# Expert choice moved behind the low parts of heads 6 and 7, first norm's statistics before the counts, five clearings issued earlier, a separate z for the last batch

## The edit

Seven things are altered in stage 2. (1) VectorE's choice of experts, spread over steps 7 to 10, is done in steps 8 and 9, each part behind the low part of that step's turned probabilities, so that the choice ends a step earlier. (2) The squares of z move from VectorE's step 4 to ScalarE's step 5. (3) The statistics of the first norm move from step 8 to behind the steps, in front of the counts; the counting products stand in front of the first q product; GpSimd ranks and scatters in front of the first norm. (4) v product 6 moves from step 10 to between q and k. (5) The last 64 columns of the heads of q and k are ordered so that two neighbouring products' parts leave PSUM in one instruction. (6) ScalarE issues five of the eight slot clearings before its first piece of stage 2, and the other three and that of the output rows in steps 3, 5, 7 and 9 of the first turn. (7) The last batch has a z buffer of its own and so does not wait until the batch before has been scattered, and its norm's scale is worked out before that scatter. The core of the diff (the rest renames buffers, or reorders the weight columns and the turn before the first):

```diff
@@ -37,6 +37,7 @@
 KEYS = 128
+EARLY_CLEARS = 5
 REST = 42
@@ -77,14 +78,13 @@
                 uses += y[0:1] if s == 9 else []
-                uses += [v[s - 4]] if s >= 4 and leads else []
-            uses += q[0:1] if leads else []
-            uses += routing[2:] if follows else []
-            uses += q[1:] + k + v[7:] if leads else []
-            return uses + y[1:]
+                uses += [v[s - 4]] if 4 <= s < 10 and leads else []
+            if not leads:
+                return uses + routing[2:] + y[1:]
+            return uses + (routing[2:] if follows else []) + q + v[6:7] + k + v[7:] + y[1:]
         self.lists = {
-            "before": xt + v[:4] + q + k + v[4:],
+            "before": xt + v[:4] + q + v[4:5] + k + v[5:],
             "first": turn(False, True),
@@ -450,6 +460,14 @@
+        def tail_banks(part, kind, n):
+            begin = {"before": 0, "first": uses.size("before")}.get(part, uses.size("before") + uses.size("first"))
+            first = (begin + uses.lists[part].index((kind, n - 1))) % GB
+            assert first + 1 < GB
+            return ring_banks[:, first:first + 2, 2 * SP:2 * SP + S].rearrange("p k s -> p s k")
         def carried(eng, row, carrier):
@@ -823,14 +843,16 @@
                     rms_scale(i - 1)
+                if follows:
+                    rank(i - 1)
+                    if part == "last":
+                        ln2_scale(i)
+                    scatter(i - 1)
                 if two_follow:
                     ln1_start(i + 2)
                     step(rs_polish(0), carry=True)
                     for t in range(2):
                         ln1_apply(t)
-                if follows:
-                    rank(i - 1)
-                    scatter(i - 1)
                 return step.n
@@ -867,7 +889,6 @@
             step.turn(at)
-            ln2_scale(LAST)
             rms_scale(LAST)
@@ -955,13 +976,17 @@
                 src = use(part, i, (kind, n))
-                src = src[:, 0:3 * SP].rearrange("p (k s) -> p k s", k=3)
+                src = src[:, 0:2 * SP].rearrange("p (k s) -> p s k", k=2)
                 main, pair = (q_h[:, 0, :], q_h[:, 1, :]) if kind == "q" else (k_h, k_hl)
-                r = pair[:, 0:ROWS].rearrange("p (s j) -> p j s", j=HEADS)
-                pairs = main[:, 0:ROWS].rearrange("p (s j) -> p s j", j=HEADS)
-                nc.scalar.copy(pairs[:, :, 2 * n:2 * n + 2], src[:, 0:2, 0:S].rearrange("p k s -> p s k"))
-                nc.scalar.copy(r[0:64, 2 * n, :], src[0:64, 2, 0:S])
-                nc.scalar.copy(r[0:64, 2 * n + 1, :], src[64:128, 2, 0:S]).then_inc(ring_act, 1)
+                by_token = lambda t: t[:, 0:ROWS].rearrange("p (s j) -> p s j", j=HEADS)
+                last = nc.scalar.copy(by_token(main)[:, :, 2 * n:2 * n + 2], src[:, 0:S, :])
+                if n % 2:
+                    a.wait_ge(main_low, (0 if part == "before" else i * 4 + 4) + 2 * (kind == "k") + n // 2 + 1)
+                    ends = tail_banks(part, kind, n)
+                    for half in range(2):
+                        js = slice(2 * (n - 1) + 2 * half, 2 * (n - 1) + 2 * half + 2)
+                        last = nc.scalar.copy(by_token(pair)[0:64, :, js], ends[64 * half:64 * half + 64])
+                last.then_inc(ring_act, 1)
@@ -982,6 +1007,12 @@
+            def squares(b):
+                a.wait_ge(z_ready, b + 1)
+                for t in range(2):
+                    nc.scalar.activation(square[:, t, :], z_of(b)[:, t, 0:D], ACT.Square,
+                                         accum_out=rms[:, 0, t:t + 1]).then_inc(z_squares, 1)
@@ -1024,9 +1055,9 @@
                 for s in STEPS:
-                    if part == "first" and s - 2 < E:
-                        clear_slots(s - 2)
-                    if part == "first" and s == HEADS + 2:
+                    if part == "first" and s in (3, 5, 7):
+                        clear_slots(EARLY_CLEARS + (s - 3) // 2)
+                    if part == "first" and s == 9:
                         clear_out()
@@ -1040,29 +1071,38 @@
                         zt_evac(part, i, i - 1)
-                    if s >= 4 and leads:
+                        squares(i - 1)
+                    if 4 <= s < 10 and leads:
                         v_evac(i, part, i + 1, s - 4)
                 if leads:
-                    for kind in "qk":
-                        for n in range(4):
-                            qk_high(i, part, kind, n)
+                    for n in range(4):
+                        qk_high(i, part, "q", n)
+                    v_evac(i, part, i + 1, 6)
+                    for n in range(4):
+                        qk_high(i, part, "k", n)
                     v_evac(i, part, i + 1, 7)
             a.wait_ge(pads_ready, 2)
             a.wait_ge(const_ready, 11)
+            a.wait_ge(h_loaded, 32)
+            for e in range(EARLY_CLEARS):
+                clear_slots(e)
             xt_high(0, "before", 0)
             for n in range(4):
                 v_evac(0, "before", 0, n)
-            for kind in "qk":
-                for n in range(4):
-                    qk_high(0, "before", kind, n)
-            for n in range(4, 8):
+            for n in range(4):
+                qk_high(0, "before", "q", n)
+            v_evac(0, "before", 0, 4)
+            for n in range(4):
+                qk_high(0, "before", "k", n)
+            for n in range(5, 8):
                 v_evac(0, "before", 0, n)
             turn(0, "first")
             with a.Fori(1, LAST) as i:
                 turn(i, "mid")
             turn(LAST, "last")
             zt_evac("after", LAST, LAST)
+            squares(LAST)
             route_exps(LAST)
@@ -1224,18 +1264,20 @@
                 src = use(part, i, (kind, n))
-                src = src[:, 0:3 * SP].rearrange("p (k s) -> p k s", k=3)
+                src = src[:, 0:2 * SP].rearrange("p (k s) -> p s k", k=2)
                 hm, lm, pair = (q_h[:, 0, :], q_l, q_h[:, 1, :]) if kind == "q" else (k_h, k_l, k_hl)
-                by_chunk = lambda t: t[:, 0:ROWS].rearrange("p (s j) -> p j s", j=HEADS)
+                by_token = lambda t: t[:, 0:ROWS].rearrange("p (s j) -> p s j", j=HEADS)
                 js = slice(2 * n, 2 * n + 2)
-                by_token = lambda t: t[:, 0:ROWS].rearrange("p (s j) -> p s j", j=HEADS)[:, :, js]
-                nc.vector.tensor_tensor(by_token(lm), src[:, 0:2, 0:S].rearrange("p k s -> p s k"), by_token(hm).bitcast(F32), ALU.subtract)
-                r = by_chunk(pair)
-                for k in range(2):
-                    j = 2 * n + k
-                    dst = by_chunk(q_l1)[0:64, j, :] if kind == "q" else r[64:128, j, :]
-                    last = nc.vector.tensor_tensor(dst, src[64 * k:64 * k + 64, 2, 0:S], r[0:64, j, :].bitcast(F32), ALU.subtract)
-                last.then_inc(ring_dve, 1)
+                last = nc.vector.tensor_tensor(by_token(lm)[:, :, js], src[:, 0:S, :], by_token(hm)[:, :, js].bitcast(F32), ALU.subtract)
+                if n % 2 == 0:
+                    last.then_inc(main_low, 1)
+                else:
+                    ends = tail_banks(part, kind, n)
+                    for half in range(2):
+                        js = slice(2 * (n - 1) + 2 * half, 2 * (n - 1) + 2 * half + 2)
+                        dst = by_token(q_l1)[0:64, :, js] if kind == "q" else by_token(pair)[64:128, :, js]
+                        last = nc.vector.tensor_tensor(dst, ends[64 * half:64 * half + 64], by_token(pair)[0:64, :, js].bitcast(F32), ALU.subtract)
+                    last.then_inc(ring_dve, 2)
@@ -1321,6 +1363,8 @@
                 v.wait_ge(slots_ranked, b + 1)
+                if z_of(b) is z_last:
+                    v.wait_ge(rows_scattered, 64 * LAST)
                 step(nc.vector.tensor_reduce(slot_f[:].rearrange("p t k o -> p (t k) o"), slot_of[:].rearrange("p t k e -> p (t k) e"),
@@ -1370,20 +1414,11 @@
                 v.wait_ge(ln2_rs, i + 1)
-                if not earliest:
+                if not earliest and z_of(i) is z_row:
                     v.wait_ge(rows_scattered, i * 64)
                 for t in range(2):
-                    last = apply(z_row[:, t, 0:D], h_mid[:, t, :], 1, t)
+                    last = apply(z_of(i)[:, t, 0:D], h_mid[:, t, :], 1, t)
                 last.then_inc(z_ready, 1)
-
-            def ln2_squares(i):
-                v.wait_ge(z_ready, i + 1)
-                for t in range(2):
-                    z = z_row[:, t, 0:D]
-                    ins = nc.vector.tensor_tensor_reduce(square[:], z, z, 1.0, 0.0, ALU.mult, ALU.add, rms[:, 0, t:t + 1])
-                    if t == 0:
-                        step(ins)
-                ins.then_inc(z_squares, 1)
@@ -1409,39 +1444,35 @@
                     if follows:
-                        if s == 7:
+                        if s == 8:
                             choose_likelihood(i - 1)
-                        if s == 8:
                             choose_most(0)
```

(82 more changed lines are left out.)

## What the kernel has to compute

```python
h = tokens(x)                      # 32 images -> 36 patch rows + 1 class row each
h = concatenate([h, txt], axis=1)  # S = 165 rows of 192 per batch
a = layernorm(h)
q, k, v = split(a @ W_qkv + b_qkv, 3)            # 8 heads of 192
attn = softmax(einsum('bhqd,bhkd->bhqk', q, k)) / sqrt(192)
h = h + (attn @ v) @ W_proj + b_proj
z = layernorm(h)
probs = softmax(z @ gate_w.T)                    # 8 experts
top_p, top_i = top_k(probs, 2); w = top_p / sum(top_p)
pos = running count of each expert over all tokens; keep = pos < cap
buf[expert, pos] = z                             # a slot per kept choice
u = 2 * buf; u = u * rsqrt(mean(u * u) + 1e-6) * norm_w
gu = u @ w13.T; g, up = split(gu, 2)
y = buf + (silu(g) * up) @ w2.T
out = h + w-weighted sum of the two y of each token
```

## Where the time went without the edit

| what | value |
|---|---|
| time, median of 3 | 2187.55 us (2183.1 to 2193.69) |
| the profiled execution, time; its span | 2189.47 us; 2187.7 us |
| busy over the span: PE, DVE, ACT, POOL | 1977.0 (90%), 1606.8 (73%), 1188.7 (54%), 1222.8 (56%) us |
| PE busy in 100 to 200 us; clock share granted | 69.18 us of 100; 0.77 |
| PE busy in 200 to 300 us; clock share granted | 96.33 us of 100; 0.94 |
| PE busy in 800 to 1200 us; clock share granted | 384.08 us of 400; 1.00 |
| PE busy in 1650 to 1700 us | 31.61 us of 50 |
| PE busy in 1700 to 1720 us | 6.75 us of 20 |

### One profiled run, no edit

One profiled execution on the slowest core, in us unless ns is written; L12 is line 12 of the kernel. 1 busy time (PEld: TensorE's weight loads), 2 busy tenths in 40 slices (PEclk: granted clock), 3 DMA queues, 4 the chain that ended last, 5 costly groups with the idle time before them and its releaser, 6 DMA issues.

```text
span 2187.7 us, 59387 instructions
## 1 busy us (share of the span) xinstructions
PE 1977.0 (90%) x17550; PEld 1877.8 (86%) x17550; DVE 1606.8 (73%) x5773; ACT 1188.7 (54%) x3994; POOL 1222.8 (56%) x2823
## 2 busy tenths in 40 slices
PE   3378999999999999999999999999997599999997
PEld 3367898999989899998989999899996499999997
DVE  3444888888888888888888888888876477777774
ACT  2343666566566656656665665666564255555553
POOL 0221666666666666666666666666656245555444
PEclk9686999999999999999999999999999699999999
DMA  9467444544454454444445544544453244444432
GB/s 201 85 193 202 127 124 118 135 123 114 116 135 117 118 136 125 114 115 132 121 118 132 130 112 115 132 122 118 128 132 83 57 76 75 74 74 74 74 48 25
DMA packets 306911, 248.89 MB, mean 114 GB/s; under 512 B 87010, under 2 KB 299585, under 8 KB 306801
## 3 DMA queue, kind: packets, MB, share of 16 engines
q1 hardware_dynamic: 249788, 217.03, 38.6%
q0 software_dynamic: 41984, 19.26, 6.7%
q10 hardware_dynamic: 15093, 12.03, 2.0%
HBM read 121.13 MB, written 108.18 MB: 105 GB/s over the span
## 4 chain that ended last, share of the span: by engine, by line
PE 33%; POOL 30%; issue 23%; DVE 5%; ACT 3%; DMA 3%; POOLq 2%; SPq 0%; ACTq 0%; DVEq 0%
PE bank L1609 29%; POOL slot_rows L783 8%; POOL probs_n L807 4%; POOL probs_n L806 3%; POOL tick L685 2%; PE bank L1774 2%; POOL rs L727 2%; ACT probs L994 2%; DMA bias_raw<-in_L_attn_b_qkv 1%; POOL x_norm L745 1%; PE bank L1907 1%; POOL x_norm L746 1%; POOL rms L753 1%; POOLq L479 1%; POOL out_rows L888 1%
## 5 line engine op out<-in xcount | busy, mean ns | idle before, releaser
L806 POOL TENSOR_TENSOR probs_n<-probs,row_inv 83x128 f32<-83x128 f32 x512 | 207.8, 406 | 245.3 <-DVE row_inv L1336 244.2
L994 ACT ACTIVATE probs<-bank,neg_max 83x165 f32<-83x165 f32 x512 | 197.9, 391 | 192.2 <-DVE neg_max L1331 189.5
L888 POOL DMA_INDIRECT out_rows<-y_out,token_i x128 | 205.6, 1607 | 86.6 <-issue 74.9
L783 POOL DMA_INDIRECT slot_rows<-z_row,slot_i x128 | 220.6, 1724 | 40.3 <-issue 37.3
L1609 PE MATMUL bank<-xt_h,wq_h 128*128 128x166 f32 x768 | 213.3, 278 | 2.0 <-DVE o_l L1352 2.0
L1609 PE MATMUL bank<-xt_l,wq_hb 128*128 128x166 f32 x768 | 213.4, 278 | 0.0
L1609 PE MATMUL bank<-xt_h,wq_l 128*128 128x166 f32 x768 | 213.2, 278 | 0.0
L1609 PE MATMUL bank<-xt_h,wq_hl 128*128 128x166 f32 x768 | 213.1, 278 | 0.0
L1774 PE MATMUL bank<-ident,probs_n 83*128 83x83 f32 x1024 | 142.5, 249 | 77.0 <-DVE pt_h L1343 54.3
L1609 PE MATMUL bank<-xt_l,wq_h 128*128 128x166 f32 x768 | 212.0, 276 | 0.0
L807 POOL TENSOR_TENSOR probs_n<-probs,row_inv 83x126 f32<-83x126 f32 x512 | 211.2, 413 | 0.0
(11 more groups left out here) (257 smaller groups left out, 8140.8 us busy)
## 6 DMA issues: line engine op xcount, KB each, us to landing
v_rows<-v_out SPq DMA_DIRECT2D x128, 288.0 KB, 2.6
v_rows<-v_out SPq DMA_DIRECT2D x128, 240.0 KB, 3.5
v_h<-v_rows SPq DMA_DIRECT2D x64, 384.0 KB
v_l<-v_rows SPq DMA_DIRECT2D x64, 384.0 KB
v_rest<-v_rows SPq DMA_DIRECT2D x192, 126.0 KB
q_h<-q_h SPq DMA_DIRECT2D x32, 330.0 KB, 3.5
slot_rows<-empty_row ACTq DMA_DIRECT2D x8, 1313.0 KB
zs_in<-slot_rows SPq DMA_DIRECT2D x32, 328.2 KB
```

Source lines behind the costliest of these rows:

```text
L783: pool.indirect_dma_start(out=slot_rows, out_offset=bass.IndirectOffsetOnAxis(ap=slot_i[0:m, t, k:k + 1], axis=0), in_=z_row[0:m, t, :], i ...
L806: nc.gpsimd.tensor_tensor(probs_n[:, g % 2, t, 0:KEYS], main, inv.to_broadcast([T0, KEYS]), ALU.mult)
L888: pool.indirect_dma_start(out=out, out_offset=bass.IndirectOffsetOnAxis(ap=token_i[:, c, t:t + 1], axis=0), in_=y_out[:, c % 2, t, :], in_ ...
L994: nc.scalar.activation(probs[:, g % 3, t, 0:S], src[:, t, 0:S], ACT.Exp, bias=neg_max[:, g, t:t + 1], accum_out=row_sum[:, g, t:t + 1]).th ...
```

## On the chip

The edit saved 0.66% of the run time.

The changed kernel takes 2174.09 us (median of 8 runs, 2168.32 to 2180.16) where the kernel before took 2188.9 us beside it (8 runs): ratio 0.9934, interval 0.9915 to 0.9953, about 15 us faster. The profiled execution took 2168.32 us with a span of 2166.4.

What follows compares the result with a forecast made beforehand. The prediction took TensorE to bound the loop, busy 384 of 400 us, so only waits and end stalls could go. Loop 18, first turn 15 and end 8 sum to 41 us, from 2187.5 to 2147, range 2124 to 2170 (8 in 10).

Steps and rivals of the forecast that it cites:

- the direction: Whole kernel: faster by over 0.5%, chance 0.91; within 0.5%, 0.05; slower, 0.04.
- the end: Last batch: own z buffer and earlier count make z near 1689 instead of 1696.7 us, moving the last scatter about 8 us.
- 18 us for the loop: Loop, step 9: TensorE's longer wait for VectorE's low part goes, 31 turns by about 0.6 us.
- 15 us for the first turn: First turn and its approach: about 33 us of stalls regained less 18 us given back, a net of 15 us.
- 33 us of stalls in the first turn: First turn: clearing issues hold ScalarE 6 to 8.6 us each and starve TensorE; spread out, they should hardly block.
- 18 us for issuing five of them early: Before ScalarE's first copy of stage 2: early clearings hold it until about 120 us, v stores queue behind; 18 us given back.
- The counts: Loop: GpSimd waits 4.2 us a turn for the counts, so ranking earlier costs it nothing and gains room, not time.

Runs made afterwards that it cites:

- the second trace: Trace of a repeat run of the changed kernel with no edit: 2174.39 us, ratio 0.9929 to the kernel before.

## Afterwards

### Why the prediction was wrong in its size

**The cause of the gain.** The change makes the kernel about 15 us faster, by two things. A turn of the loop fell from 47.94 to 47.58 us, 10 to 11 us over 30 turns, and the end between the last turn's statistics and the experts from 66.8 to 58.0 and 59.6 us in two traces. The rearranged clearings gave nothing that the times show: with them put back into the first turn the ratio to the old kernel was 0.9934, the same as with them moved. The forecast of 41 us, to 2147 us, had the direction and the end right; its other two terms, 18 us for the loop and 15 us for the first turn, measured 10 to 11 us and nothing.

**The loop: the right wait, a third of it gone.** The forecast took 18 us from the wait ahead of head 7's transposes, 0.6 us a turn, because the first piece of the expert choice stood ahead of VectorE's low part of head 6. The step that failed was that this wait "should go" once the choice had moved. It was 0.62 us before and 0.36 to 0.41 after. This is VectorE in the kernel before: three instructions of the choice, then the first low part of head 4:

```profile
1002.52 0.17 DVE L1286 TENSOR_REDUCE r<-rt 83x2 f32<-83x16 f32 x1
1002.72 0.16 DVE L1287 RECIPROCAL r<-r 83x2 f32<-83x2 f32 x1
1002.91 0.17 DVE L1288 TENSOR_TENSOR rt<-rt,r 83x16 f32<-83x16 f32 x1
1003.21 0.25 DVE L1351 TENSOR_TENSOR o_l<-bank,o_h 128x84 fp32r<-128x84 f32 x1
```

and the last of ScalarE's high parts of head 4, which it needs:

```profile
1002.74 0.24 ACT L1011 CAST o_h<-bank 64x84 fp32r<-64x84 f32 x1
```

In the changed kernel this is TensorE's wait:

```profile
996.45 0.50 PE L1805 MATMUL bank<-ident,probs_n 83*128 83x83 f32 x4 [0.36 <-DVE pt_h L1387]
```

and these are VectorE's lines just ahead of it:

```profile
993.66 0.16 DVE L1380 RECIPROCAL row_inv<-row_sum 83x1 f32<-83x1 f32 x1
994.03 0.16 DVE L1380 RECIPROCAL row_inv<-row_sum 83x1 f32<-83x1 f32 x1 [0.21 <-ACT probs L1025]
994.62 0.25 DVE L1395 TENSOR_TENSOR o_l<-ring_banks,o_h 128x84 fp32r<-128x84 f32 x1 [0.43 <-ACT o_h L1042]
...
995.24 0.54 DVE L1287 SCALAR_TENSOR_TENSOR v_out<-ring_banks,v_out 96x384 fp32r<-96x384 f32 x1
995.71 0.31 DVE L1386 TENSOR_TENSOR pt_l<-bank,pt_h 128x166 fp32r<-128x166 f32 x1
995.94 0.37 DVE L1387 SCALAR_TENSOR_TENSOR pt_h<-pt_h,low_rows,bank 128x166 fp32r<-128x166 f32 x1
```

And ScalarE's, which make the inputs:

```profile
994.35 0.24 ACT L1042 CAST o_h<-ring_banks 64x84 fp32r<-64x84 f32 x1
...
994.86 0.44 ACT L1031 CAST pt_h<-bank 128x332 fp32r<-128x332 f32 x1
```

The three instructions of the choice that left step 7 had largely filled a time in which VectorE would have waited for ScalarE's high parts of head 4. These were ready at 1002.74 + 0.24 = 1002.98 us and VectorE took them up at 1003.21, so only 0.23 us could come back there. Without the choice VectorE idles 0.43 us, and then the low parts of head 4 and of v product 3 still run first: head 6's input is ready at 994.86 + 0.44 = 995.30 us, and its low part starts at 995.71. With the choice moved alone the old kernel came to 2185.9 us from 2192.8 and the wait to 0.41. With the low part of v product 3 moved behind head 6's as well, the changed kernel fell to 2164.9 us beside 2189.6, the turn to 47.24 us, and the waits for VectorE from two a turn to one. So the wait was VectorE's queue, and the choice only one piece of it; the other pieces had not been followed back to ScalarE. The remaining 0.12 us a turn between the choice alone (47.71) and the whole change (47.58) belong to the squares, the joined instructions or the new order of products; which of them was not taken apart. VectorE's busy time fell by 132 us, from 1606.8 to 1474.8, and the kernel's time by only about 15: most of that work stood where nothing waited for it.

**The first turn: a gain given back.** The forecast put 33 us of stalls in the first turn, all but gone when the clearings are spread, against 18 us for issuing five of them early: 15 us net. Two steps failed: the price was put too low, and the stalls were to go with the blocking issues. The price: from the start of stage 2 to the first scores it takes 30.6 us before and 50.4 and 56.0 after, 20 to 25 us more. In the first of these two traces ScalarE is held for 23.5 us, its first copy comes 16.7 us later, counted from the start of stage 2, and the first stores of v are slower (the longest takes 7.2 us to land, before 4.3). The gain: from its first scores to those of the next turn the first turn takes 65.5 and 57.9 us, before 84.3, where a turn of the loop takes 47.6; 19 and 26 us came back, and not 33. There the issues no longer block ScalarE, but the transfers remain. GpSimd's timeline shows it:

```profile
159.68 0.40 POOL L827 TENSOR_TENSOR probs_n<-probs,row_inv 83x126 f32<-83x126 f32 x1
170.02 0.99 POOL L809 TENSOR_TENSOR h_res<-h_res,proj_bias 83x384 f32<-83x384 f32 x1 [9.94 <-DMA h_res<-h_rows]
```

The load of h_res takes about 8 us to land, where in the loop it takes 2.0, and everything behind it on GpSimd waits, so TensorE loses 7 to 10 us there, and in one trace 7.1 us more for the copy of o_h (landing 11.9 us after its issue, 3.3 in the loop). The clearings move 12.03 MB in a stretch where all queues together carry some 180 GB/s; moving their issue moved the stall from ScalarE to whoever next needed a transfer. Before the change these loads landed no faster (7.2 us; 10.7 and 12.5 us for the two copies of o_h), but then TensorE waited 18.6 us for VectorE's low parts, which ScalarE's stalls held up, 0.3 us for GpSimd and not at all for the copies. With two early clearings instead of five the first copy came at 107 us instead of 119 or more, and waits of 10.0 us for GpSimd and 6.4 us for the copy of q_h took its place; the time, 2173.9 us, did not leave that of the change. That the traffic and not only the issue is the limit is thus borne out, though the split between the two was not measured.

A third thing the forecast put at nothing: TensorE's granted clock. Before, the first turn's 411 matmuls kept TensorE busy for 60.2 of its 84.3 us at a granted clock of 0.74, so it was idle for 24 us and not for 33; after, 414 and 413 matmuls took 49.5 us at 0.87 and 45.4 at 0.91. So 11 and 15 us of the 19 and 26 that the first turn gained are the same work in less time, and only the rest is waiting that went. The clock also accounts for the 6 us between the two traces in the stretch ahead of the first turn: the same 159 matmuls took 23.6 us in the one and 29.7 in the other. There, in the second trace, the granted clock was 0.98 from 131 to 141 us, with TensorE busy for 8.4 of the 10 us, and 0.50, the lower of its two levels, from 141 to 154 us, with TensorE busy throughout. No run separates the clock from the stalls, so how much of it the clearings cause stays open.

The Trainium skill, "DMA: Bandwidth & Descriptors", section "Issuing engines are not separate DMA queues", says that transfers started by different engines run on the same 16 DMA engines and interleave. The landing times above, on SyncE's queue while ScalarE's is clearing, agree. The page adds that the time to initiate a transfer is usually small beside the transfer; here the issue of the third clearing alone held ScalarE for 7.72 us, and the measurement decides.

**The end: right.** The forecast of 8 us, from the last batch's own z and an earlier count, measured 8.8 and 7.2 us. With the own z and the earlier scale taken back alone, the end took 65.9 us, VectorE waiting 10.3 us for the scatter; the whole time of that kernel, 0.993 of the old one with an interval of 0.002 to either side, does not show the loss, and a difference of this size lies at the edge of what it could show, so the claim rests on the traces. Counted from the statistics of turn 31, z is made after 31.9 us, before after 40.9: 9 us earlier, where the forecast had nearly 8. From there GpSimd's order rules: it scatters the batch before from 1674.41 to 1682.3 us, and only then scales and ranks, so that the last scatter starts 46.4 us behind the same mark, before 55.0.

**The counts.** GpSimd now waits 7.4 us a turn for the counts (200.0 in 27 turns) instead of 4.2, and that costs TensorE nothing, as forecast: its waits for GpSimd's scaling from 300 to 1600 us are 17.9 us, before 17.8.

### What to carry to other kernels

When work is taken off an engine's queue ahead of a wait, walk back along that queue to the next piece that has to come from another engine: the gain ends there, and here it was 0.25 of 0.62 us until one more piece was moved as well. Bulk clearing by DMA was not made free here by issuing it earlier; look for a stretch where the transfers that the other engines need are few, and count what each of them will wait. When a stretch in front of a loop gets shorter, compare the number of matmuls and TensorE's busy time in it before calling all of it stalls removed. An improvement of 7 us in a run of 2180 us is read from the stretch of the trace in which it lies, in more than one trace, and not from the whole time.

### What was not expected of the hardware

Of five clearings of 1313 KB issued one behind the other on an otherwise quiet queue, the first took ScalarE 0.63 us, the second 3.01, and the next three 7.72, 6.67 and 5.31: the engine that issues is held, as if the transfers ahead had first to drain, though no run looks into the queue. Spread over steps some 5 us apart, three of the later ones took 0.32, 0.32 and 1.11 us.
